# Weights and centroids stored transposed by the host, and the low parts of the weights computed on GpSimd

**Profile.** The page is one execution under the profiler, slowest core; times in us unless marked ns, Lnnn a source line. Parts: engine busy times, 40 slices in busy tenths (PEclk is TensorE's granted clock), DMA queues, the critical chain, the costliest instruction groups (busy, mean ns, idle before and its releaser), DMA issues.

```text
span 245.8 us, 3757 instructions
## 1 busy us (share of the span) xinstructions
PE 238.3 (97%) x1376; PEld 208.1 (85%) x1376; DVE 144.5 (59%) x209; ACT 46.6 (19%) x66; POOL 39.8 (16%) x27
## 2 busy tenths in 40 slices
PE   8798999999999999999999999999999999999993
PEld 7687999999888887898888889888888988888893
DVE  3774999999533217995474465447455643444343
ACT  2464555555212010101101010100101010000000
POOL 4033333333801200300030030003003000000000
PEclk9999999999999999999999999999999999999999
DMA  5778777750300001655314405221331413111112
GB/s 176 220 258 287 266 270 267 268 176 0 128 0 3 0 0 43 214 172 171 128 45 128 146 24 171 76 97 43 128 128 43 151 64 127 43 43 43 43 56 73
DMA packets 13530, 29.00 MB, mean 118 GB/s; under 512 B 3888, under 2 KB 4944, under 8 KB 13520
## 3 DMA queue, kind: packets, MB, share of 16 engines
q1 hardware_dynamic: 13376, 28.59, 34.5%
q0 software_dynamic: 144, 0.28, 0.4%
HBM read 20.47 MB, written 8.39 MB: 117 GB/s over the span
## 4 chain that ended last, share of the span: by engine, by line
PE 91%; SPq 4%; DMA 3%; issue 1%; DVE 1%
PE ps_big L563 67%; PE ps_big L476 9%; PE ps_score_t L489 6%; PE ps_score L563 5%; PE ps_turn L468 3%; DMA w_raw<-ffn_w_dram 2%; SPq L159 2%; DMA subj_i<-subjects_dram 1%; SPq L155 1%; SPq L148 1%; PE ps_score L498 1%; SPq L168 0%; PE ps_score_t L587 0%; PE ps_turn L595 0%; DVE w_raw L413 0%
## 5 line engine op out<-in xcount | busy, mean ns | idle before, releaser
L563 PE MATMUL ps_big<-wt_hi,y_hi 128*128 128x512 f32 (+1 forms) x256 | 96.6, 377 | 0.0
L563 PE MATMUL ps_big<-wt_lo,y_hi 128*128 128x512 f32 (+1 forms) x256 | 96.3, 376 | 0.0
L563 PE MATMUL ps_big<-wt_hi,y_lo 128*128 128x512 f32 (+1 forms) x256 | 96.2, 376 | 0.0
L404 DVE TENSOR_TENSOR w_raw<-ps_big,cond_bias 128x512 f32<-128x512 f32 (+1 forms) x32 | 21.0, 657 | 68.9 <-PE ps_big L563 68.9
L212 POOL TENSOR_TENSOR y_lo<-y_all,y_hi 128x1024 fp32r<-128x1024 f32 x14 | 33.5, 2392 | 148.8 <-ACT y_hi L259 148.8
L563 PEld LDWEIGHTS ps_big<-wt_hi,y_hi 128*128 128x128 f32 x256 | 48.2, 188 | 9.1 <-issue 0.4
L563 PEld LDWEIGHTS ps_big<-wt_hi,y_lo 128*128 128x128 f32 x256 | 48.2, 188 | 8.9
L563 PEld LDWEIGHTS ps_big<-wt_lo,y_hi 128*128 128x128 f32 x256 | 48.2, 188 | 8.5
L259 ACT ACTIVATE y_hi<-y_all 128x1024 fp32r (+1 forms) x28 | 29.6, 1058 | 110.8 <-PE ps_big L563 78.6
L476 PE MATMUL ps_big<-mix_w,x_sb 128*128 (+1 forms) x256 | 31.8, 277 | 1.6 <-issue 1.3
L476 PEld LDWEIGHTS ps_big<-mix_w,x_sb 128*128 128x128 f32 x256 | 30.0, 192 | 2.8 <-issue 1.8
(11 more groups left out here) (52 smaller groups left out, 111.3 us busy)
## 6 DMA issues: line engine op xcount, KB each, us to landing
x_sb<-x_dram SPq DMA_DIRECT2D x27, 512.0 KB, 4.0
out_dram<-x_sb SPq DMA_DIRECT2D x28, 256.0 KB, 2.0
w_raw<-ffn_w_dram SPq DMA_DIRECT2D x8, 512.0 KB, 3.6
out_dram<-x_sb SPq DMA_DIRECT2D x8, 128.0 KB, 1.9
x_sb<-x_dram SPq DMA_DIRECT2D x2, 256.0 KB, 3.7
mix_w<-cond_w_dram SPq DMA_DIRECT2D x32, 16.0 KB, 2.9
cond_bias<-ffn_b_dram SPq DMA_DIRECT2D x1, 512.0 KB, 4.1
y_all<-centroids_dram POOLq DMA_DIRECT2D x1, 256.0 KB, 4.0
```

The lines of the kernel that those rows point to most:

```text
L404: dve.tensor_tensor(stage[:, min(bank, 3), at:at + columns], product_banks[bank][:, at:at + columns], ffn_bias[:, first:first + columns], ...
L563: mm = pe.matmul(product_banks[bank][:, at:at + columns], y[:, c, k, :], w[:, c, first:first + columns], start=(c == 0 and m == 0), stop=( ...
```

**Starting point.**

| | us |
|---|---|
| Time, median of 3 (247.71 to 248.17) | 247.89 |
| The profiled execution's own span | 245.8 |
| TensorE matmuls busy | 238.3 (97%) |
| VectorE busy | 144.5 (59%) |
| ScalarE busy | 46.6 (19%) |
| GpSimd busy | 39.8 (16%) |

**Task.**

```python
w = weights[subjects]; b = biases[subjects]
y = jnp.einsum('bct,bcd->bdt', x, w) + jnp.transpose(b, (0, 2, 1))   # (32, 64, 1024)
y = y.reshape(-1, 1024)                                              # (2048, 1024)
dots = softmax(y @ centroids.T / 0.1, axis=-1)                       # 64 centroids
hits = dots > 0.01
query_sel = any(hits, axis=1)
row_sel = any(hits, axis=0)[assignments]
dense = y @ ffn_w.T + ffn_b
out = x + where(query_sel[:, None] & row_sel[None, :], dense, 0)
```

**Patch.** The host passes `ffn_w` transposed and the centroids transposed and tiled to (128, 8, 64). TensorE's transposes of both are gone. A block of weights is now 128 input features (one chunk of the dense product for all 1024 outputs) instead of 128 outputs. ScalarE rounds a whole block from `w_raw` in one instruction, and GpSimd computes its low part, after the low part of the even tile. SyncE issues the first block behind the loads of the first four tiles, and it reuses a buffer of raw weights when the low part of its block is done. The first dense product waits for all eight low parts.

```diff
--- before.py
+++ after.py
@@ -38,8 +38,8 @@
 
     B, C, T = x.shape
     S, _, D = cond_w.shape
-    O, _ = ffn_w.shape
-    K, _ = centroids.shape
+    _, O = ffn_w.shape
+    _, _, K = centroids.shape
     R = B * D
     TILES = R // P
     PER = P // C
@@ -99,8 +99,8 @@
         ones_rows = sb("ones_rows", [P, P], F32R)
 
 
-        bias_rows = wt_lo[0:2 * S, 0:R // BANK, O - BANK:O]
-        cent_raw = y_all[0:K, TILES - 1, :, :].rearrange("k c r -> k (c r)")
+        bias_rows = wt_lo[0:2 * S, FC - R // BANK:FC, O - BANK:O]
+        cent_raw = y_all[:, TILES - 1, 0:QC, :].rearrange("p c r -> p (c r)").rearrange("p (c k) -> p c k", k=K)
 
         stage = w_raw[:, :, :].rearrange("p a (b n) -> p (a b) n", n=BANK)
         row_bits = cond_bias[:, 0:O].bitcast(I32)
@@ -129,8 +129,8 @@
         mix_w_zeroed, ones_ready = sem("mix_w_zeroed"), sem("ones_ready")
         subj_ready, bias_hi_ready, bias_split = sem("subj_ready"), sem("bias_hi_ready"), sem("bias_split")
         bias_rows_ready, bias_spread, bias_kept = sem("bias_rows_ready"), sem("bias_spread"), sem("bias_kept")
-        cent_turned, cent_hi_ready, cent_split = sem("cent_turned"), sem("cent_hi_ready"), sem("cent_split")
-        w_turned, w_hi_ready, w_split = sem("w_turned"), sem("w_hi_ready"), sem("w_split")
+        cent_hi_ready, cent_split = sem("cent_hi_ready"), sem("cent_split")
+        w_hi_ready, w_split = sem("w_hi_ready"), sem("w_split")
         mixed, y_kept, y_hi_ready = sem("mixed"), sem("y_kept"), sem("y_hi_ready")
         y_lo_even, y_lo_odd = sem("y_lo_even"), sem("y_lo_odd")
         scored, scores_out, scores_turned, summed = sem("scored"), sem("scores_out"), sem("scores_turned"), sem("summed")
@@ -160,8 +160,6 @@
                                  cond_w[bass.ds(subject, 1), :, :].rearrange("a c d -> (a c) d")).then_inc(mix_w_loaded[k], 16)
 
             sp.dma_start(subj_i[:, :], subjects[0, :].partition_broadcast(K)).then_inc(subj_loaded, 16)
-            load_w(0, 0)
-
             sp.dma_start(x_sb[:, 0, 0:T // 2], x_rows[0:P, 0:T // 2]).then_inc(first_x_loaded, 16)
             sp.wait_ge(subj_loaded, 16)
             load_mix_w(0, 0)
@@ -169,6 +167,7 @@
             for k in range(1, G):
                 load_x(k, k)
                 load_mix_w(k, k)
+            load_w(0, 0)
             load_w(1, 1)
             with sp.Fori(1, GROUPS) as g:
                 for k in range(G):
@@ -176,7 +175,7 @@
                     load_x(g * G + k, k)
                     load_mix_w(g * G + k, k)
                     if k == 0 or k == 2:
-                        sp.wait_ge(w_turned, 4 * g - 4 + k + 2)
+                        sp.wait_ge(w_split, 2 * g + k // 2 - 1)
                         load_w(2 * g + k // 2, k // 2)
 
             sp.wait_ge(mixed, TILES)
@@ -212,6 +211,13 @@
             eng.tensor_tensor(y_lo[:, :, k, :], y_all[:, bass.ds(i, 1), :, :].rearrange("p a c r -> p (a c) r"),
                               y_hi[:, :, k, :].bitcast(F32), ALU.subtract).then_inc(signal, 1)
 
+        def weights_lo(eng, j, n):
+
+            eng.wait_ge(w_hi_ready, j + 1)
+            eng.tensor_tensor(wt_lo[:, bass.ds(j, 1), :].rearrange("p a o -> p (a o)"), w_raw[:, n, :],
+                              wt_hi[:, bass.ds(j, 1), :].rearrange("p a o -> p (a o)").bitcast(F32),
+                              ALU.subtract).then_inc(w_split, 1)
+
         @block.gpsimd
         def _(pool):
 
@@ -235,6 +241,7 @@
             with pool.Fori(0, GROUPS) as g:
                 for k in (0, 2):
                     lower(pool, g * G + k, k, G * g + k + 1, y_lo_even)
+                    weights_lo(pool, 2 * g + k // 2, k // 2)
 
 
             pool.wait_ge(assign_loaded, 16)
@@ -247,12 +254,11 @@
 
         @block.scalar
         def _(act):
-            def weights_hi(j, n):
-
-                for q in range(2):
-                    act.wait_ge(w_turned, n + q + 1)
-                    act.activation(wt_hi[:, QC * q:QC * q + QC, bass.ds(j * P, P)],
-                                   ps_turn[:, q, :].rearrange("p (c o) -> p c o", o=P), ACT.Copy).then_inc(w_hi_ready, 1)
+            def weights_hi(j, n, landed):
+
+                act.wait_ge(w_loaded[n], landed)
+                act.activation(wt_hi[:, bass.ds(j, 1), :].rearrange("p a o -> p (a o)"), w_raw[:, n, :],
+                               ACT.Copy).then_inc(w_hi_ready, 1)
 
             def upper(i, k):
 
@@ -277,23 +283,22 @@
                 act.activation(cond_bias[:, q * BANK:(q + 1) * BANK], ps_score[:, :], ACT.Copy).then_inc(bias_kept, 1)
 
 
-            weights_hi(0, 0)
             bias_from_psum(0)
-            act.wait_ge(cent_turned, 1)
-            act.activation(cent_parts[:, :, 0, :], ps_score_t[:, :].rearrange("p (c k) -> p c k", k=K),
-                           ACT.Copy).then_inc(cent_hi_ready, 1)
+            act.wait_ge(cent_loaded, 16)
+            act.activation(cent_parts[:, :, 0, :], cent_raw, ACT.Copy).then_inc(cent_hi_ready, 1)
             upper_now(0, 0)
             bias_from_psum(1)
             upper_now(0, 1)
             bias_from_psum(2)
             upper_now(0, 2)
-            weights_hi(1, 2)
+            weights_hi(0, 0, 16)
             bias_from_psum(3)
             scores_from_psum(1)
             upper_now(0, 3)
+            weights_hi(1, 1, 16)
             with act.Fori(1, GROUPS) as g:
                 for k in (0, 2):
-                    weights_hi(2 * g + k // 2, 4 * g + k)
+                    weights_hi(2 * g + k // 2, k // 2, 16 * g + 16)
                     upper_now(g, k)
                     exponentials(2 * g + k // 2 - 1)
                     scores_from_psum(2 * g + k // 2)
@@ -336,14 +341,6 @@
                                   bias_parts[:, :].bitcast(F32).unsqueeze(1).to_broadcast([2 * S, per_bank, D]),
                                   ALU.mult).then_inc(bias_rows_ready, 1)
 
-            def weights_lo(j, n):
-
-                for q in range(2):
-                    dve.wait_ge(w_hi_ready, n + q + 1)
-                    o = bass.ds(j * P, P)
-                    dve.tensor_tensor(wt_lo[:, QC * q:QC * q + QC, o], ps_turn[:, q, :].rearrange("p (c o) -> p c o", o=P),
-                                      wt_hi[:, QC * q:QC * q + QC, o].bitcast(F32), ALU.subtract).then_inc(w_split, 1)
-
             def add_cond_bias(g, k):
 
                 dve.wait_ge(mixed, G * g + k + 1)
@@ -376,15 +373,13 @@
 
             dve.wait_ge(bias_kept, 1)
             add_cond_bias(0, 0)
-            weights_lo(0, 0)
             dve.wait_ge(cent_hi_ready, 1)
-            dve.tensor_tensor(cent_parts[:, :, 1, :], ps_score_t[:, :].rearrange("p (c k) -> p c k", k=K),
+            dve.tensor_tensor(cent_parts[:, :, 1, :], cent_raw,
                               cent_parts[:, :, 0, :].bitcast(F32), ALU.subtract).then_inc(cent_split, 1)
             add_cond_bias(0, 1)
             add_cond_bias(0, 2)
             lower_odd(1, 1, 2)
             add_cond_bias(0, 3)
-            weights_lo(1, 2)
             lower_odd(3, 3, 4)
             dve.wait_ge(bias_kept, 4)
             with dve.Fori(1, GROUPS) as g:
@@ -392,7 +387,6 @@
                     add_cond_bias(g, k)
                     centre(2 * g + k // 2 - 1)
                     add_cond_bias(g, k + 1)
-                    weights_lo(2 * g + k // 2, 4 * g + k)
                     find_hits(2 * g + k // 2 - 1, g * G - G + k)
                     lower_odd(g * G + k + 1, k + 1, G * g + k + 2)
 
@@ -461,14 +455,6 @@
 
         @block.tensor
         def _(pe):
-            def turn_weights(j, n):
-
-                for q in range(2):
-                    for c in range(QC):
-                        mm = pe.transpose(ps_turn[:, q, c * P:(c + 1) * P],
-                                          w_raw[:, n, (QC * q + c) * P:(QC * q + c + 1) * P], ident[:, :])
-                    mm.then_inc(w_turned, 1)
-
             def mix(g, k, chunks=range(FC)):
 
                 s = k % 2
@@ -512,8 +498,6 @@
 
                 pe.matmul(ps_score[:, 0:P], ones_rows[:, :].bitcast(F32), ones_rows[:, :].bitcast(F32), start=True, stop=True)
             pe.wait_ge(ident_ready, 1)
-            pe.wait_ge(w_loaded[0], 16)
-            turn_weights(0, 0)
             pe.wait_ge(mix_w_zeroed, PER)
             for k in range(G):
                 pe.wait_ge(mix_w_loaded[k], 16 * PER)
@@ -525,17 +509,9 @@
                     spread_bias(0)
                     pe.wait_ge(x_loaded[0], 16)
                     mix(0, 0, range(FC // 2, FC))
-                    pe.wait_ge(cent_loaded, 16)
-                    for c in range(FC):
-                        mm = pe.transpose(ps_score_t[:, c * K:(c + 1) * K], cent_raw[:, c * P:(c + 1) * P], ident[0:K, 0:K])
-                    mm.then_inc(cent_turned, 1)
                 else:
                     pe.wait_ge(x_loaded[k], 16)
                     mix(0, k)
-                if k == 3:
-                    pe.wait_ge(w_loaded[1], 16)
-                    pe.wait_ge(w_split, 2)
```

(12 more changed lines are left out.)

**Predicted.** TensorE was taken to bound the kernel, with SyncE setting the first stage's pace after the change. The first dense product starting some 1.2 us later, minus a little for earlier tiles, gave 247.9 + 0.8 = 248.7 us, range 245.5 to 251.0.

**After the run.** New time over old: 1.066, so slower.

The changed kernel took 264.59 us (median of 4, 262.75 to 267.4) against 247.8 us in the same job (median of 4, 247.3 to 248.17): a ratio of 1.066, 95% interval 1.062 to 1.071. It is slower by about 17 us, where 248.7 us had been predicted.

The account below looks back on a forecast made before the run.

Parts of the forecast that it names:

- the terms for the loads: First stage: SyncE needs 5.87 us per two tiles and a weight block, and stands still some 4 us at the start.
- TensorE's pair of tiles was to fall from 6.58 to 5.7 us: First stage: TensorE's pair drops to 5.7 us, so SyncE, needing 5.87 us for its issues, sets the pace.
- SyncE was to stand still until about 21.6 us: Start of first stage: SyncE waits some 4 us for GpSimd's first low part, after the first block lands near 18 us.
- The first dense product was to wait for GpSimd's last low part: End of first stage: it waits for all eight low parts, so starts some 1.2 us later than 62.55 us.
- the strongest case for the other side: First stage: SyncE keeps its lead, TensorE's pairs take 5.7 us, about 4 us lost at the end; about 245.5 us; faster 0.34.
- The step to a start at 63.8 us: End of first stage: ScalarE copies until 59 us, then two GpSimd low parts of 2.39 us each give 63.8 us.
- the unhindered row of VectorE: Tile 14, first stage: after mixing of 1.8 us, VectorE frees itself and adds the bias by about 58 us.
- a load of tile 14 near 49.5 us: SyncE's queue, first stage: the load of tile 14 moves from 45.56 us to near 49.5 us after SyncE's wait.

**Why the prediction missed.**

The forecast was 248.7 us, range 245.5 to 251.0, 0.8 us slower. The direction was right, in part by a route that the forecast did not have; the size was not. The largest part of the loss had no term in its sum, nor had TensorE's clock, and the terms for the loads were too small.

**The main cause, which the prediction did not have.** With its inputs moved to SBUF and its subtraction moved to GpSimd, the split of the weights collides with what VectorE reads there. VectorE's instructions with two SBUF inputs stand still until GpSimd's running instruction ends. In the changed kernel the low part of an odd tile took 3.37 instead of 1.22 us and the instruction that finds the hits 1.38 instead of 0.29 us, 3.2 us for each pair of tiles against the 1.36 us that VectorE was relieved of. A pair took 8.3 instead of 6.58 us, and the four such pairs are 7.0 of the 17.6 us between the two profiled spans. With GpSimd's low parts of the weights replaced by memsets, which read nothing, VectorE's low part was back at 1.21 us, the first dense product began at 68.24 instead of 78.23 us, and the kernel took 256.88 instead of 264.59 us. That is 7.7 of the 17 us. Where the weight loads were moved as well, the same memsets took 10.2 us off, from 262.85 to 252.63 us. With the subtraction moved back to VectorE but still reading SBUF it stood still itself (2.74 us) and the kernel took 260.6 us; the kernel before with one more reading instruction on GpSimd, which nobody waited for, took 252.88 instead of 247.58 us. The Trainium skill, "SBUF — State Buffer", section "Who interferes with whom", says that a VectorE instruction with two SBUF inputs contends with a GpSimd instruction that reads SBUF, and not with one that only writes; the 1.21 us under memsets and the 3.37 us under a subtraction agree. The prediction took each duration from a row in which the two engines' reads of SBUF happened not to meet, and so put the standing still at nothing.

**TensorE's pair of tiles was to fall from 6.58 to 5.7 us, so that SyncE's 5.9 us would set the pace.** This failed for the changed kernel: VectorE set the pace, at 8.3 us. Its direction holds once VectorE is free: with memsets in place of GpSimd's low parts and the weight loads moved, the chain that ended last ran along SyncE's queue, TensorE waited 6.2 us for mixing weights, VectorE idled, and the kernel still took 251.63 us. Its size was short even there: SyncE took 6.0 and 6.5 us in turn, the forecast had taken the shorter of two pairs that alternate (6.41 and 5.87 us before), and a pair of tiles took 6.4 us on average, hardly less than the 6.58 of the kernel before. The gain of the transposes (8.6 us of TensorE's busy time) was thus not to be had by freeing VectorE alone.

**SyncE was to stand still until about 21.6 us for the first low part.** Right in kind, too short: the low part ended at 23.26 us in the changed kernel, TensorE then waited 4.2 us for mixing weights, and the pair of tiles in which it did took 11.04 instead of 6.58 us, 4.5 of the 17.6 us. Moving the wait behind the odd tile alone let the first dense product begin 4.3 us earlier, but the kernel took 262.85 us, hardly less than 264.59; on top of the memsets the same move took that pair of tiles from 10.04 to 6.04 us and let the product begin 3.5 us earlier, and the kernel took 252.63 after 256.88 us.

**The first dense product was to wait for GpSimd's last low part.** Right: the strongest case for the other side had put it at about 4 us, and TensorE waited 3.8 us. The step to a start at 63.8 us failed, since it built on the unhindered row of VectorE and on a load of tile 14 near 49.5 us, which came at 56.71 us; the start was at 78.23 us.

**TensorE's clock was left out.** In the kernel before the granted clock was 1.00 throughout the first stage. After TensorE had waited 4.24 us for mixing weights, it was 0.61 at 26 to 32 us, and the next 16 mixing matmuls took 3.77 us where 1.8 us is usual; behind the waits ahead of the dense stage the first dense product took 7.34 instead of 5.47 us, 1.9 us more. The Trainium skill, "TensorE: Matmul & The Clock Gate", section "What's actually happening", has a busy clock of 2.4 GHz and an idle one of 1.2 GHz; the lower clock behind TensorE's waits of 4.24, 2.06 and 2.19 us agrees, and it makes an idle microsecond of TensorE cost more than one.

What stays open: the best of the experiments is still 4 us slower than before. In its trace the first dense product, at the lower clock, is 1.8 us longer than before (7.31 instead of 5.47 us), and it begins 2.8 us later (65.30 instead of 62.55 us). How that later start divides between late loads and the wait for the last low part (3.2 us) is not shown; no kernel took these apart.

**What to carry to other kernels.**

When work moves from VectorE to GpSimd, or an operand from PSUM to SBUF, list every VectorE instruction with two SBUF inputs and lay it beside every GpSimd instruction that reads SBUF: where they met here, the price was the rest of the other's instruction, not an added share. An engine as busy in a stage as VectorE was here (5.6 of 6 us in the steady part) has no room for that, even when the change takes work from it. And taking an engine off the path gives only what the next limit allows: here SyncE needs 6.0 to 6.5 us a pair.

**What was not expected of the hardware.**

The wait goes both ways, by who comes first. Near 25 us VectorE was first, and GpSimd's instruction took longer. The timeline of the changed kernel:

```profile
23.22 2.35 POOL L211 TENSOR_TENSOR y_lo<-y_all,y_hi 128x1024 fp32r<-128x1024 f32 x1
...
23.70 2.94 DVE L211 TENSOR_TENSOR y_lo<-y_all,y_hi 128x1024 fp32r<-128x1024 f32 x1 [2.68 <-ACT y_hi L265]
...
25.53 3.34 POOL L217 TENSOR_TENSOR wt_lo<-w_raw,wt_hi 128x1024 f32 x1
```

VectorE waits for GpSimd's end at 25.57 us and runs to 26.64; GpSimd's next instruction takes 3.34 instead of 2.40 us, 0.94 us more and near the 1.07 us that VectorE was at work. With memsets in the place of GpSimd's subtractions neither engine's instruction was longer where they overlapped, and one memset of 128 x 1024 floats took 0.95 us.
